# Stationary operands of 114 and of 128 columns in attention scores and in one-hot list products

### What is the reference?

```python
h = tokenize(x); h = concatenate([h, txt], axis=1)           # 64 sequences of 228 tokens, 256 wide
h = h + attention_block(layernorm(h))
h = h + expert_block(layernorm(h))

# attention_block, 16 heads of 16; q and k are normalised
attn = einsum('bqhd,bkhd->bhqk', q, k) + bias                # the score products
attn = softmax(where(causal, attn * scale, -1e6))
# then attn @ v, the output projection, and a perceptron 256 -> 1024 -> 256

# expert_block: 8 experts; each takes its k = 3648 best of the N = 14592 rows
scores = softmax(xt @ Wr)
G, idx = top_k(scores.T, k)                                  # the row lists
X_in = xt[idx]
h = gelu(einsum('ekd,edh->ekh', X_in, W1) + b1)
X_e = einsum('ekh,ehd->ekd', h, W2) + b2
out = zeros(N, D).at[idx].add(G[..., None] * X_e)
```

### Which lines change?

The keys are turned into the first half of the tile and the queries into the second. The stationary side of each score product is now 128 columns beginning at the keys' tile; the columns beyond the 114 keys are whatever follows in memory, and the 14 further rows of the result are not read. The stationary one-hot tiles and the zero tile have 128 columns in place of 114, and VectorE compares with 128 values.

```diff
-        oh_b = [s2(f"oh_b{k}", [T, LT, T], BF16) for k in range(2)]
+        oh_b = [s2(f"oh_b{k}", [T, LT, 128], BF16) for k in range(2)]
...
-        zero_w = s2("zero_w", [T, T], BF16)
+        zero_w = s2("zero_w", [T, 128], BF16)
...
-                    last = pe.transpose(dst[:, s * W + t * T:s * W + (t + 1) * T],
+                    last = pe.transpose(dst[:, (1 - s) * W + t * T:(1 - s) * W + (t + 1) * T],
                                         qkp[:, t, h:h + 2, :].rearrange("p h d -> p (h d)"), ident_h[:, :])
...
-                pe.matmul(dst[0:T, hh, 0:S], qkT[rows, pair, 1, o:o + T], qkT[rows, pair, 0, o:o + S],
-                          start=True, stop=True)
-                last = pe.matmul(dst[0:T, hh, S:QW], qkT[rows, pair, 1, o + T:o + S], qkT[rows, pair, 0, o + T:o + S],
+                columns = qkT[rows, pair, :, :].rearrange("p s w -> p (s w)")
+                pe.matmul(dst[:, hh, 0:S], columns[:, o:o + 128], columns[:, W + o:W + o + S], start=True, stop=True)
+                last = pe.matmul(dst[:, hh, S:QW], columns[:, o + T:o + T + 128], columns[:, W + o + T:W + o + S],
                                  start=True, stop=True)
...
-                pe.matmul(Y[0][0:T, 0:2 * SLOTC], zero_w[:, :], iota_b[:, 0:2 * SLOTC],
+                pe.matmul(Y[0][:, 0:2 * SLOTC], zero_w[:, :], iota_b[:, 0:2 * SLOTC],
...
-                    last = pe.matmul(Y[0][0:T, 0:2 * SLOTC], oh_b[k][:, t, :],
+                    last = pe.matmul(Y[0][:, 0:2 * SLOTC], oh_b[k][:, t, :],
...
-                bs = flat_b[:, bass.ds(n * LT, LT)].unsqueeze(2).to_broadcast([T, LT, T])
+                bs = flat_b[:, bass.ds(n * LT, LT)].unsqueeze(2).to_broadcast([T, LT, 128])
...
-                dve.tensor_tensor(oh_b[k][:, :, :], bs, iota_b[:, 0:T].unsqueeze(1).to_broadcast([T, LT, T]), ALU.is_equal)
+                dve.tensor_tensor(oh_b[k][:, :, :], bs, iota_b[:, :].unsqueeze(1).to_broadcast([T, LT, 128]), ALU.is_equal)
```

### What does the profiler show before the change?

One profiled execution on the slowest core, in us unless ns is written; L12 is line 12 of the kernel. 1 busy time (PEld: TensorE's weight loads), 2 busy tenths in 40 slices (PEclk: granted clock), 3 DMA queues, 4 the chain that ended last, 5 costly groups with the idle time before them and its releaser, 6 DMA issues. The chain is left out here.

```text
span 4180.4 us, 83027 instructions
## 1 busy us (share of the span) xinstructions
PE 3624.0 (87%) x28702; PEld 2335.8 (56%) x28702; DVE 2633.1 (63%) x5224; ACT 2085.8 (50%) x3424; POOL 1761.9 (42%) x1395
## 2 busy tenths in 40 slices
PE   2688889889889898888898897269999999999997
PEld 1466666656666665666566565145555555555554
DVE  3566766766767667667667665665555555555554
ACT  1454444454444444444444543245556655565554
POOL 1123333233233233233332321037666666666666
PEclk8799999999999999999999998579999999999999
DMA  7322322322222223223223211613332323323222
GB/s 138 43 38 43 51 37 43 51 39 45 46 45 48 37 47 51 37 43 51 39 41 51 40 22 53 171 44 47 62 66 46 64 45 66 66 44 67 45 45 46
DMA packets 297490, 219.83 MB, mean 53 GB/s; under 512 B 107846, under 2 KB 284680, under 8 KB 297208
## 3 DMA queue, kind: packets, MB, share of 16 engines
q1 hardware_dynamic: 188562, 155.40, 19.3%
q0 software_dynamic: 107264, 62.29, 9.6%
q10 hardware_dynamic: 1496, 0.01, 0.0%
HBM read 115.76 MB, written 62.74 MB: 43 GB/s over the span
## 5 line engine op out<-in xcount | busy, mean ns | idle before, releaser
L1709 DVE SCALAR_TENSOR_TENSOR hTs<-hTe,scales,hTs 128x456 f16<-128x456 f32 x514 | 322.4, 687 | 446.1 <-ACT hTs L1208 446.1
L1514 DVE TENSOR_TENSOR pr<-pr,bias_t 114x684 f32<-114x684 f32 x512 | 476.5, 955 | 178.7 <-ACT pr L1075 178.4
L1884 POOL DMA_INDIRECT out_dram<-contrib,idx_cur x256 | 532.8, 2081 | 101.3 <-issue 76.8
L1075 ACT ACTIVATE pr<-SC 114x684 f32<-114x684 f32 x512 | 377.6, 745 | 319.1 <-PE SC L479 319.1
L949 PE MATMUL SC<-xgT,ws 128*128 128x456 f16 x2316 | 469.0, 357 | 0.0
L1877 POOL DMA_INDIRECT xg<-xn_rows,idx_cur x264 | 394.9, 1496 | 117.2 <-issue 61.2
L398 PE MATMUL G<-img,w1t 128*128 128x392 f32 x768 | 345.2, 541 | 74.3 <-DMA img<-turned 56.7
L949 PEld LDWEIGHTS SC<-xgT,ws 128*128 128x128 f16 x2316 | 227.3, 98 | 220.7 <-issue 2.9
L539 PE MATMUL SC<-yT,w1m 128*128 128x456 f16 x1536 | 323.1, 357 | 18.5 <-ACT yT L1107 11.2
L1208 ACT ACTIVATE hTs<-hTe,scales 128x456 f16<-128x456 f32 x514 | 330.7, 670 | 0.0
L1810 POOL TENSOR_TENSOR rstd<-mv,ln_eps 114x4 f32<-114x4 f32 x32 | 22.9, 716 | 729.5 <-DVE mv L1369 729.5
(11 more groups left out here) (274 smaller groups left out, 7252.5 us busy)
## 6 DMA issues: line engine op xcount, KB each, us to landing
raw<-in_x_dram SPq DMA_DIRECT2D x192, 196.0 KB, 6.3
img<-turned SPq DMA_DIRECT2D x384, 98.0 KB, 2.8
we<-in_L_ffn_W_dram SPq DMA_DIRECT2D x34, 1024.0 KB, 7.5
out_dram<-stage SPq DMA_DIRECT2D x32, 456.0 KB
xn_rows<-stage SPq DMA_DIRECT2D x32, 456.0 KB
xg<-xn_rows,idx_cur POOLq DMA_INDIRECT x264, 3.8
out_dram<-contrib,idx_cur POOLq DMA_INDIRECT x256, 5.5
bias_by_distance<-pr SPq DMA_DIRECT2D x1, 2429.6 KB, 30.1
```

Of the source, the lines that this page charges most:

```text
L1075: act.activation(pr[g % 4][:, :, :], SC[g % 2][0:T, :, 0:QW], ACT.Exp).then_inc(exp_done, 1)
L1514: dve.tensor_tensor(pr[g % 4][:, :, :], pr[g % 4][:, :, :], bias_t[:, 2 * pair:2 * pair + 2, :], ALU.mult).then_inc(probs_done, 1)
L1709: dve.scalar_tensor_tensor(hTs[:, 1, m, :], hTe[:, m, :], scale_at(scales, 2, e), hTs[:, 0, m, :], ALU.mult, ALU.subtract).then_inc(h_spli ...
L1884: pool.indirect_dma_start(out=out_rows, out_offset=bass.IndirectOffsetOnAxis(ap=idx_cur[k4][:, t:t + 1], axis=0), in_=contrib[k][:, t, :], ...
```

### How long did it take before?

| what | before |
|---|---|
| median of three runs | 4191.89 us |
| lowest, highest | 4186.33, 4194.12 us |
| span of the profiled execution | 4180.4 us |
| TensorE busy with products | 3624.0 us, 87% |
| VectorE, ScalarE, GpSimd busy | 63%, 50%, 42% |
| ScalarE idle before the exponentials (L1075), ended by the scores (L479) | 319.1 us |
| one comparison that makes the stationary one-hot tiles (L1662, 73 of them) | median 2049 ns |
| products of the row lists (L928) | 1168 |

### What was predicted before the run?

TensorE was taken to bound the first phase, with GpSimd limiting gains in the second. Scores 24 us and row lists 7 us sum to 31 us: 4192 less 31 is 4161 us, range 4118 to 4188 us.

### What happened to the run time?

The kernel now needs 1.2% more time.

| what | before | after |
|---|---|---|
| median of four runs each | 4190.39 us (4186.33 to 4194.12) | 4234.94 us (4228.33 to 4237.6) |
| ratio after to before, 95% interval | | 1.0121 (1.0105 to 1.0137) |
| span of the profiled execution | 4180.4 us | 4235.8 us |
| mean granted TensorE clock, share of 2.4 GHz | 0.959 | 0.941 |

A forecast was written before the change was run, and what follows sets the result against it.

The forecast's parts named there:

- A 128-column load is short on 64 rows too: Score loads, first phase: a 128-column load on 64 rows assumed as short as the 99 ns one, against 130 ns.
- The scores bring 24 us: two loads by 31 ns in each block, three quarters of it kept: First-phase attention: 62 ns saved per block of four score products, 32 us over 512 blocks, of which 24 us counted.
- What TensorE saves in the attention shortens the phase: First phase: TensorE bounds it, ScalarE waiting for scores in about two thirds of blocks, so 24 us come back.
- The lists gain 0.70 us a group in loads and lose 0.25 us by the longer comparison: Second-phase row lists: 0.45 us a group left, 29 us over 64 groups, if TensorE alone set the pace.
- The load term: Row lists, second phase: 16 loads by 44 ns save 0.70 us a group.
- GpSimd takes most of that away, 7 us stay: Second phase: a shorter TensorE group mostly lengthens its wait for gathered rows; a quarter of 29 us counted, 7 us.
- the named way to the slower side: 64-row load not shortened, GpSimd pacing every second-phase group, comparison 0.25 us longer in 64 groups: 4208 us; slower by over 0.2%: 0.06.

### Why was the prediction wrong?

The forecast was 31 us faster, 4161 us. Measured were 4235 against 4190 us, a ratio of 1.0121 (1.0105 to 1.0137). The main cause is TensorE's clock in the first phase. In nearly all of its 32 iterations TensorE stands idle for 3.3 us before the perceptron's second layer, and the next 48 products run partly at 1.2 GHz if the clock has fallen. Before, that cost 1.7 us in about every second iteration; with the change it costs 2.9 us in nearly every one (8.39 us for the 48 products, 5.45 at the full clock), 62 us of longer products in all. Against it the rest of the iterations got 17 us shorter, some 13 us of it by the scores' loads, so that the first phase got 45 us longer. Filling the pause with 465 useless products brought the changed kernel to 4144.85 us, 0.9926 (0.99 to 0.9952) of the kernel before, and these 48 products to 5.45 us each time. What the change did was to make the iteration some 0.4 us shorter, by the scores' part: with that part alone the kernel took 1.0106 (1.0082 to 1.013) of the kernel before, with the same 8.4 us for the 48 products.

Point by point:

- *A 128-column load is short on 64 rows too.* Right, though no row had shown it: 130 ns became 96 ns, and 143 became 102 in the lists. The Trainium skill, page "TensorE: Matmul & The Clock Gate", section "Weight-path perf modes — Fast Weight Load (FWL) and DoubleRow", ties the fast load to 128 weights of a type other than FP32. The trace agrees.
- *The scores bring 24 us: two loads by 31 ns in each block, three quarters of it kept.* Right in its way, too large. A block went from 0.29 to 0.25 us, not by 62 ns, and with the pause filled in both kernels an iteration went from 75.97 to 75.55 us: 0.42 us by 31 is 13 us.
- *What TensorE saves in the attention shortens the phase.* This is the step that failed. It held the rest of the iteration fixed and put nothing, without a reason, for TensorE's clock after the pause; the clock cost 62 us of longer products where the saving was 13. The row that warned of it was there and was not read: the products of L561 took 299 ns on average into one bank and 273 into the other, with 103 us of idle time before the first. That the wide loads do not bring the clock down by themselves is shown by two things. The whole change with one score product repeated in every second block has all wide loads and more work, and took 1.0055 (1.0038 to 1.0072) of the kernel before, where the whole change took 1.0121. And in the kernel before, with no wide load in the scores, the 48 products twice took 8.3 us, as after the change. What goes with the clock is the length of an iteration whose clock holds: 76.00 us gave a mean of 77.0 us (the clock low in about every second), 75.90 gave 77.4 (two of three), and 75.55, known from the filled kernel, gave 78.5 (nearly every one). Shorter meant slower.
- *The lists gain 0.70 us a group in loads and lose 0.25 us by the longer comparison.* The loss was right: 2.05 us became 2.28, and TensorE now waits 0.35 us in nearly every group, where it waited 0.11. The load term was too large, as it counted the whole length of each load; the 16 products went from 1.03 to 0.64 us, 0.39. The undisturbed group went from 21.28 to 21.13 us, and to 20.89 us where the load was wide and the comparison as short as before.
- *GpSimd takes most of that away, 7 us stay.* GpSimd's part in it was seen, the sign was not. Groups that GpSimd paces went from about 21.87 to 22.12 us, the size of the longer comparison. This was part of the named way to the slower side, there as 16 us for 64 groups; it held for some 20 of them. The row lists alone made the kernel 12 us slower, 1.0028 (1.001 to 1.0047); the 7 us between the second phases of two single traces are within what one execution differs from another (9 us between two traces with the same second phase). With the comparison kept at 114 columns and the wide load left in, GpSimd's groups went back to 21.9 us and the kernel to 0.9994 (0.9979 to 1.001), neither faster nor slower than before.

GpSimd's gather is held up by the comparison: one that began 0.99 us into it took 2.70, 2.94 and 2.70 us beside comparisons of 2.05, 2.28 and 2.05 us. It is so all over the trace of the kernel before: of the 45 gathers that began during such a comparison 40 ended 1.60 to 1.64 us after its end, and of the 18 scatters 17 ended 2.3 to 2.4 us after it; the other gathers take 1.2 us in the median and the other scatters 1.8 us, and the 59 gathers during which a comparison began 1.1 us in the median, so they were not held up. The Trainium skill, page "SBUF — State Buffer", section "SBUF: two separate sides", has VectorE and GpSimd share one pair of ports, which whoever starts first holds for the whole instruction; of VectorE's instructions it names, among others, those with two inputs in SBUF, as the comparison has, against a GpSimd instruction that reads SBUF. The times fit such a lock; that a gather's or scatter's issue is such an instruction, and that the port is what it waits for, no trace here shows.

What stays open: why just these lengths of an iteration give a low clock in none, some or all of them. The runs show that it goes with the length of the iteration. That this works through where the pause falls in time from one iteration to the next is the likely reading and is not shown by itself, and the runs do not let one compute the share ahead of time. How the lists' part would fare with the scores' change and a filled pause in its best form was not tried.

### What carries over to other kernels?

Where a loop has a pause of TensorE of some microseconds, its clock is part of the loop's length, and any change elsewhere in the loop, even a saving of 0.4 us, can bring the loop to a length at which the clock is low every time. Look for products of one shape that take longer after the pause than others of that shape, compare the kernels with the pause filled, and judge the change by that. And an operand padded for one engine's sake has a price on the engine that makes it: pad with zeros that are written once, not with more comparison. Here the zeros took the row lists from 12 us slower than before to no difference, and not to a gain.

### What did the runs show of the hardware?

- Useless work made the kernel faster: 15 products of 456 columns in a 3.3 us pause of each iteration took the kernel before from 4177.88 to 4152.01 us and held the granted clock at 2.4 GHz after it (5.45 us for 48 products in place of 5.45 and 7.12 in turn). The page "TensorE: Matmul & The Clock Gate" of the Trainium skill, section "Part 1: The HAM clock gate", tells of the two levels and of a clock that follows how busy TensorE has been; the traces agree.
- With a shorter iteration the block behind the pause settled at the same length in every iteration, 78.51 us to within a few hundredths, for nearly the whole phase; with an iteration of 75.90 us where the clock holds it came round in threes, with one of 76.00 us in twos, with a break or two in the phase. The clock after a pause is a regular pattern here, not noise.
- A gather or scatter that GpSimd began to issue during VectorE's comparison of two tiles in SBUF ended a nearly fixed time after that comparison, 1.6 us a gather and 2.35 us a scatter; a gather begun before it was not held up (1.1 us in the median).
- 64-row loads of 128 columns gain as 114-row ones do (130 to 96 ns), with two heads side by side on the array.
